# Two bf16 parts of the row maxima made by ScalarE and VectorE, picks before their copy, and a new order of steps, in an eight-core two-layer kernel

## The chip, the cores and the metric

The kernel runs on the 8 cores of one Trainium2 chip, each with one sequence of 512 tokens of 128 features; the cores share nothing. A core has TensorE (matmuls, into eight PSUM banks of 128x512 float32), VectorE, ScalarE, GpSimd and SP, which here only issues transfers. Each works through its own list of instructions in order, and they meet at semaphores. The time is device microseconds of the slowest core, here the median of three runs.

## What is computed

Two layers, each `x = x + s * g`. The parts that the change and the prediction touch:

```python
xn = _layernorm(x)
# layer 0
s = mamba2_block(xn)                 # conv taps and in-projection, scan by chunks, MLP with gelu
h = xn + attention(rmsnorm(xn))      # 16 heads of 8 features, softmax, on 512 tokens
logits = rmsnorm(h) @ gate_w.T       # 8 experts, top 2
g = silu(h + sum_e we[:, e] * expert_e(rmsnorm(h)))
x = x + s * g
# layer 1
xn = _layernorm(x)
s = linear_attention(xn)             # q, k of unit length, no softmax
aff = xn @ centroids.T
assign = argmax(aff)                 # each token goes to one of 8 experts
alpha = sigmoid(aff[assign])
g = silu(alpha * expert_assign(xn) + (1 - alpha) * xn)
x = x + s * g
```

## The kernel before

**One list of steps for all engines.** `strands()` (L99) lists the steps of each part of the work in their own order: `k` fillers that keep TensorE busy, `a` the start and the attention, `x` the expansion of q and k, `m` the row maxima, `s` the Mamba block, `o` and `b` what follows the attention, `e` the 8 experts for each half of the tokens, `l` the second layer, `f` its routed experts. The string `WEAVE` (L91) says, letter by letter, from which strand the next step comes, and `order()` (L180) merges them. Every engine then walks the same merged list and does its share of each step, if it has one: TensorE by the table at L868, ScalarE at L1058, VectorE at L1497, GpSimd at L1653. So the string sets the order on each queue, and an instruction that waits holds all that stands behind it on its engine. PSUM banks are given out along the same list, seven in a ring (L176), and a step waits until the last user of its bank has read it (`bank_free`, L439). SP issues its transfers in an order of its own (L388 to L427); nothing in the string moves them, only the semaphores they wait for.

**Start.** TensorE runs fillers (L571) until the input is normalised; "norm" turns it (L436), "q, k, v" projects it (L531 to L535). q and k are split into three bf16 parts, and "expand" (L451) spreads them by selection matmuls (L465) for eight pairs of heads. For the Mamba block GpSimd multiplies the convolution taps into the in-projection ("taps", L1589, three products) as soon as the table of the taps, `pack_w` (L392), is there; TensorE's step "in" c (L589, eight matmuls) waits for product c.

**Row maxima.** The softmax takes the maximum of each row of scores off inside the score matmul. For that, "max" n (L470) makes 128 rows of scores (L477), 64 times, and VectorE reduces each over 512 keys (L1127). After every eighth, "turn max" g turns the eight columns of maxima (L482); there are eight such groups. ScalarE writes the first bf16 part, negated (`first_part`, L886), VectorE the remainder (`remainder`, L1133), GpSimd the second and the third part (`max_parts`, L1538 and L1539). VectorE's remainder of group g waits for GpSimd's third part of group g - 1. SP waits for the third part, stores the three parts to memory (L398), waits for that, and loads them back as three more rows of q (L404). "score" 8g, the first one of the group (L487, L497), waits for that load. ScalarE takes the exponentials (L901), "values" (L501, L511) multiplies with v, "turn out" turns the result, and VectorE normalises it. When a half is whole, "turn att", "attention out" (L553, with VectorE's sums and statistics at L1184 to L1101) and "norm 3" (VectorE L1192, TensorE L542) lead to the experts.

**Mamba.** "seg", "xtok" (GpSimd's four products for each chunk, L1558 to L1568), "grow" (L608, VectorE L1222 and L1224) and "y" (L616, L618, VectorE L1231 and L1232, GpSimd L1574 and L1575) stand between the attention's steps.

**Experts.** "gate" and "up" (L689), "down" (L724) for 16 pairs of half and expert. ScalarE takes the silu (L1001), VectorE the product (L1302) and the weighted sum (L1314). In the second half gate and up use banks 0 to 3 in turn and every down bank 4, so a down waits until VectorE has taken the one before:

```python
gate_bank = lambda u: bank(("gate", u)) if u < E else PS[u % 2]
down_bank = lambda u: bank(("down", u)) if u < E else PS[4]
```

**Routing.** After the last down, a chain leads through VectorE's sums, "silu 0", "residual", GpSimd's inverse roots, "norms", "turn xn" (L736) and "affinity" (L746, VectorE L1340) to the pick of each token's expert (L1345), its one-hot form, and "ranks" (L798 to L803), which says where each token goes; "sort" gathers tokens by matmul. 14 filler steps ("keep routing", L578) stand in TensorE's list beside the chain. Behind it come eleven blocks of routed experts (L849, L864), the gather of their results by GpSimd ("home"), the share of the overflow blocks ("spill back" L818, "back" L1486), the second layer's attention output (L788, VectorE L1386) and "output" (L1494, L1495).

Of the kernel before, what the change touches and what calls it, by code (L numbers as in the profile page):

```python
# [18 lines left out]
ALU = mybir.AluOpType  # L19
ACT = mybir.ActivationFunctionType  # L20
# [10 lines left out]
E, TOPK = 8, 2  # L31
# [17 lines left out]
NH = 2  # L49
TH, JH = T // NH, NT // NH  # L50

GROUPS = NH * NG
MAXES = GH * JH

# [22 lines left out]

# [12 lines left out]

WEAVE = """kkkkkkkkkakakkakkkxkxmmxmmxmmxsxmmksmmmmmsmmmmsmxxmmmssssmmmammsksskmmamammssmasamsammksaaamammaaamaamaammaaaa  # L91
amosmaaamsaaammamaassmasmamaaasaaammaasamaammaamaomaamaoosmmmabsaamamaasmmsaasmaamamabsaaaaaaaabmmaaaaamessseb
ebeeseoaaaaaeeaoaaaaeoaaasesoesebeseebeseesbeeeeeeseeebebsleeleeeleleeeeeleeeeeeeeflelfflfllfffllflfffffflffff
fllflfffflfffflffffflffffffffffffffffffffffffflfff"""

# [3 lines left out]
def strands():  # L99

    a = [("a", "stats"), ("a", "norm"), ("a", "q, k, v")]
# [8 lines left out]
    m = []  # L110
# [17 lines left out]
    for h in range(NH):  # L128
        l += [(step, h) for step in ("silu 0", "residual")] + [("q, k, v", h - 1)][:h]
        l += [(step, h) for step in ("norms", "turn xn", "affinity", "one-hot", "bias 2")]  # L130
# [19 lines left out]
    f += [(step, h) for step in ("back", "output") for h in range(NH)]  # L150
    return {"a": a, "k": front, "o": o, "b": halves, "x": x, "m": m, "s": s, "e": e, "l": l, "f": f}

# [35 lines left out]
def build(nc, x, pack_f, pack_s, pack_a, pack_w, pack_b, pack_c, b2, out):  # L188
    ORDER = order()
    with ExitStack() as ctx:  # L190
# [180 lines left out]
        up_bank = lambda u: bank(("up", u)) if u < E else PS[2 + u % 2]  # L371
        down_bank = lambda u: bank(("down", u)) if u < E else PS[4]

# [56 lines left out]
        def _(pe):  # L430
# [8 lines left out]
            def bank_free(use):  # L439

                if use in FREED:
                    signal, count = FREED[use]
                    pe.wait_ge(S[signal], count)
                return bank(use)
# [270 lines left out]
            def down(u):  # L715
                e = u % E
                pe.wait_ge(S["hid"], u + 1)
                if u < E:
                    bank_free(("down", u))
                elif u > E:  # L720
                    pe.wait_ge(S["eacc"], JH * u)
                for j in range(JH):
                    for c in range(2):
                        ins = mmul(chunk(down_bank(u), j), chunk(hid[:, u % 3, c], j), chunk(C["ew2T"], 2 * e + c),  # L724
                                   start=(c == 0), stop=(c == 1))
                ins.then_inc(S["ed_ps"], 1)
# [35 lines left out]

            def project_1(h):
                for j in range(JH * h, JH * (h + 1)):

                    if j == 1 or j == NT - 1:
                        pe.wait_ge(S["qkv"], j - j // JH)
                    mmul(PS[Q_BANK(j)][:, 0:3 * D], chunk(xn1T, j), C["wqkv"], start=True, stop=True
                         ).then_inc(S["qkv_ps"], 1)
# [109 lines left out]
        def _(act):  # L879
            A = nc.scalar.activation  # L880

            def first_part(g):
                act.wait_ge(S["tr_mx"], g + 1)
                if g:
                    act.wait_ge(S["m_store"], 16 * g)
                A(mpart[:, 0, :], bank(("turn max", g))[0:MAXES, 0:P], ACT.Copy, scale=-1.0  # L886
                  ).then_inc(S["m1"], 1)

            def expand(g):
# [177 lines left out]
        def _(dve):  # L1067
# [61 lines left out]
            def remainder(g):  # L1129
                dve.wait_ge(S["m1"], g + 1)  # L1130
                if g:
                    dve.wait_ge(S["m3"], g)
                V.scalar_tensor_tensor(mrem[:, :], bank(("turn max", g))[0:MAXES, 0:P], -1.0, mpart[:, 0, :],  # L1133
                                       ALU.mult, ALU.subtract).then_inc(S["mr"], 1)

            def normalise(g):
# [200 lines left out]
            def affinity(h):  # L1337
# [5 lines left out]
                best(tiles)  # L1343
                V.tensor_copy(tw[:, 0, own], top[:, own, 0]).then_inc(S["topf"], 1)
                V.tensor_tensor(picked[:, own, :], bc(C["iota"], JH), wide(topf[:, own, 0]), ALU.is_equal  # L1345
                                ).then_inc(S["picked"], 1)
                dve.wait_ge(S["picked"], h + 1)

# [160 lines left out]
        def _(pool):  # L1509
# [23 lines left out]

            def max_parts(g):
                pool.wait_ge(S["mr"], g + 1)
                if g:
                    pool.wait_ge(S["m_store"], 16 * g)
                link(G.tensor_copy(mpart[:, 1, :], mrem[:, :]))  # L1538
                G.tensor_tensor(mpart[:, 2, :], mrem[:, :], mpart[:, 1, :], ALU.subtract).then_inc(S["m3"], 1)  # L1539
                pool.wait_ge(S["m3"], g + 1)  # L1540

            def stage_a(step):
# [101 lines left out]
            def layer1(step):  # L1644
                if step == "inverse lengths":
# [6 lines left out]

            does = {"a": stage_a, "attention out": attention_out, "turn max": max_parts, "xtok": weigh, "y": outcome, "s": mamba,  # L1653
                    "residual": residual, "l": layer1, "f": routing, "home": come_back}
# [79 lines left out]
```

## Time and profile before

| what | before |
|---|---|
| runs | 200.37, 200.98, 201.25 us; median 200.98 |
| the profiled execution | 200.45 us |
| its span, slowest core (core 1) | 198.5 us |
| spans of the eight cores | 196.3 to 198.5 us |
| TensorE, its weight loads | 185.4 us (93%), 127.5 us (64%) |
| VectorE, ScalarE, GpSimd | 132.0 us (66%), 115.8 us (58%), 57.3 us (29%) |

Times in the trace count from the span's first instruction, on the slowest core. Busy time of TensorE takes in the modelled ends of pipelined matmuls. A row of a timeline has the start, the time taken, the engine, the line, the operation with what it writes and reads, how many neighbours were merged, and in brackets the idle time of the engine before it with what ended it.

### The profile page before, as it was taken

How to read it: one execution, taken by the hardware profiler on the slowest of the kernel's cores; microseconds unless marked ns; L12 is line 12 of the kernel's file. 1: busy time of each engine (PE TensorE's matmuls, PEld its weight loads, DVE VectorE, ACT ScalarE, POOL GpSimd, SP SyncE). 2: the span in 40 equal slices, each digit the busy share in tenths (PEclk: the TensorE clock that was granted, in tenths of full speed). 3: DMA queues.
4: the chain of work that ended last, by engine and by line, in shares of the span. 5: the costliest groups of instructions: out<-in, count | busy, mean ns of one | idle time of the engine just before them, and what ended most of it. 6: DMA issues, size and time to landing. Idle time of an engine off the chain costs nothing. (4 is left out here: it accounts for less than half of the span.)

```text
span 198.5 us, 3881 instructions; the slowest of 8 cores (196.3 to 198.5 us)
## 1 busy us (share of the span) xinstructions
PE 185.4 (93%) x1379; PEld 127.5 (64%) x1379; DVE 132.0 (66%) x390; ACT 115.8 (58%) x234; POOL 57.3 (29%) x86
## 2 busy tenths in 40 slices
PE   6999999999999999899999999999989987999860
PEld 2442534644443665497787889999854877899760
DVE  3467857778889998649555436867566886376245
ACT  0368616878998666893989996232211266264510
POOL 0507101677489263430220100030011062300510
PEclk9999999999999999999999999999999999999997
DMA  7899563404134123013000000000000003200111
GB/s 116 268 352 332 183 177 97 125 1 130 13 119 125 20 109 94 35 15 116 0 0 5 0 0 0 3 2 0 0 0 3 0 26 101 61 28 30 39 26 53
DMA packets 7138, 13.94 MB, mean 70 GB/s; under 512 B 872, under 2 KB 5328, under 8 KB 6864
## 3 DMA queue, kind: packets, MB, share of 16 engines
q1 hardware_dynamic: 6864, 13.17, 22.7%
q0 software_dynamic: 256, 0.52, 0.9%
q8 instruction: 11, 0.18, 0.3%
q14 instruction: 7, 0.06, 0.1%
HBM read 11.88 MB, written 1.82 MB: 69 GB/s over the span
## 5 line engine op out<-in xcount | busy, mean ns | idle before, releaser
L1127 DVE TENSOR_REDUCE mx<-ps 128x1 f32<-128x512 f32 x64 | 40.2, 681 | 5.5 <-PE ps L477 5.2
L901 ACT ACTIVATE pr<-ps 128x512 f32<-128x512 f32 x64 | 34.2, 615 | 5.6 <-PE ps L497 5.2
L689 PE MATMUL ps<-h,tab_b 128*128 128x256 f32 x128 | 32.3, 384 | 0.0
L689 PEld LDWEIGHTS ps<-h,tab_b 128*128 128x128 f32 x128 | 22.4, 190 | 3.1 <-issue 1.1
L1302 DVE TENSOR_TENSOR keys<-tab_w,ps 128x512 f32<-128x512 f32 x16 | 11.0, 686 | 15.9 <-ACT tab_w L1001 14.8
L571 PE MATMUL ps<-still 128*128 128x512 bf16 x68 | 18.9, 411 | 1.8 <-DVE still L1151 1.8
L1001 ACT ACTIVATE tab_w<-ps 128x512 f32<-128x512 f32 x16 | 9.4, 596 | 14.9 <-PE ps L689 14.8
L724 PEld LDWEIGHTS ps<-tab_b,keys 128*128 128x128 f32 x128 | 16.4, 191 | 1.9 <-issue 1.2
L724 PE MATMUL ps<-tab_b,keys 128*128 128x128 f32 x128 | 17.0, 276 | 0.0
L511 PE MATMUL ps<-pr,vext 128*9 128x256 f32 x256 | 16.6, 380 | 0.0
L477 PE MATMUL ps<-keys,qx 64*128 64x512 bf16 x64 | 15.4, 381 | 0.0
L497 PE MATMUL ps<-qx,keys 64*128 64x256 bf16 x128 | 15.3, 271 | 0.0
L1050 ACT ACTIVATE pr<-ps,tab_c 128x128 f32<-128x128 f32 x32 | 9.1, 367 | 6.4 <-PE ps L849 6.4
L571 PEld LDWEIGHTS ps<-still 128*128 128x128 bf16 x68 | 6.5, 107 | 9.6 <-issue 3.8
L1314 DVE SCALAR_TENSOR_TENSOR hb<-ps,we,hb 128x128 f32<-128x128 f32 x32 | 9.7, 344 | 2.3 <-PE ps L724 1.7
L589 PE MATMUL ps<-before,tab_w 128*128 128x512 f32 x24 | 11.1, 605 | 0.0
L1529 POOL TENSOR_SCALAR smB<-mvB 128x2 f32<-128x2 f32 x2 | 0.4, 222 | 35.6 <-DVE mvB L1089 35.6
L511 PEld LDWEIGHTS ps<-pr,vext 128*9 128x9 f32 x256 | 5.6, 90 | 7.3 <-issue 2.9
L864 PE MATMUL ps<-tab_c,pr 128*128 128x128 f32 x64 | 8.5, 275 | 1.1 <-DVE pr L1472 1.1
L1472 DVE COPY pr<-ps 128x128 f32<-128x128 f32 x11 | 3.2, 289 | 9.6 <-PE ps L864 6.9
L849 PE MATMUL ps<-tab_b,tab_c 128*128 128x128 f32 x64 | 8.6, 278 | 0.7 <-DVE tab_b L1463 0.7
L477 PEld LDWEIGHTS ps<-keys,qx 64*128 64x128 bf16 x64 | 4.4, 93 | 6.9 <-issue 4.6
(275 smaller groups left out, 358.2 us busy)
## 6 DMA issues: line engine op xcount, KB each, us to landing
tab_c<-pack_c SPq DMA_DIRECT2D x7, 600.5 KB
tab_b<-pack_b SPq DMA_DIRECT2D x1, 3072.0 KB, 21.3
tab_a<-pack_a SPq DMA_DIRECT2D x1, 1302.5 KB, 10.3
tab_w<-pack_w SPq DMA_DIRECT2D x1, 768.0 KB, 12.4
xs_scratch<-zeros SPq DMA_DIRECT2D x1, 704.0 KB, 5.7
tab_c<-pack_c SPq DMA_DIRECT2D x1, 600.0 KB
ys_scratch<-pr SPq DMA_DIRECT2D x8, 64.0 KB, 1.5
tab_s<-pack_s SPq DMA_DIRECT2D x1, 384.5 KB, 6.2
```

The source lines that it names most:

```text
L477: mmul(bank_free(("max", n))[:, :], qx[own, g, j * P:(j + 1) * P], kx[own, g, :], start=True, stop=True).then_inc(S["mx_ps"], 1)
L497: ins = mmul(to[:, TH * (k % 2):TH * (k % 2 + 1)], kx[own, h // 2, k * P:(k + 1) * P], qx[own, h // 2, TH * half:TH * (half + 1)], start=T ...
L511: ins = mmul(PS[O_BANK][32 * i:32 * i + DH + 1, at_column:at_column + TH], vext[:, 2 * kp + k, GH * (g % NG) + i, :], pr[:, GH * (v % 2) + ...
L571: mmul(to[:, :], still[:, 0:P], still[:, :], start=True, stop=True)
L589: ins = mmul(to[:, :], taps[:, c, k, :], before[:, k:k + T], start=(k == 0), stop=(k == TAPS - 1))
L689: ins = mmul(to[:, c * TH:(c + 1) * TH], chunk(w, 2 * e + c), h3[:, h * TH:(h + 1) * TH], start=True, stop=True)
L724: ins = mmul(chunk(down_bank(u), j), chunk(hid[:, u % 3, c], j), chunk(C["ew2T"], 2 * e + c), start=(c == 0), stop=(c == 1))
L901: A(pr[:, GH * (u % 2) + i, :], bank(("score", n))[:, :], ACT.Exp, scale=float(DH) ** -0.5).then_inc(S["ex"], 1)
L1001: A(sa_flat[:, u % 2, :], gate_bank(u)[:, :], ACT.Silu).then_inc(S["sa"], 1)
L1127: V.tensor_reduce(mx[:, half, h, j:j + 1], bank(("max", n))[:, :], AX.X, ALU.max).then_inc(S["mx"], 1)
L1302: V.tensor_tensor(hid[:, u % 3], sa[:, u % 2], up_bank(u)[:, :].rearrange("p (c t) -> p c t", c=2), ALU.mult).then_inc(S["hid"], 1)
L1314: V.scalar_tensor_tensor(hb[:, j, :], chunk(down_bank(u), k), we[:, j, e:e + 1], hb[:, j, :], ALU.mult, ALU.add).then_inc(S["eacc"], 1)
```

## The change

The second and third bf16 part of each group's maxima go from GpSimd to ScalarE and VectorE: ScalarE, after its first part, waits for VectorE's remainder and copies it to bf16; VectorE, after its remainder, waits for that copy and subtracts. VectorE's wait for the third part of the group before goes. In "affinity", the pick comes before the copy of the largest affinity. The last "down" gets bank 0 and waits for ScalarE to have read that bank instead of for VectorE's last sum. "q, k, v" of the first half becomes a strand of its own and waits for the turned norms. And the string is a new one.

```diff
 GROUPS = NH * NG
+LAST = NH * E - 1
...
-WEAVE = """kkkkkkkkkakakkakkkxkxmmxmmxmmxsxmmksmmmmmsmmmmsmxxmmmssssmmmammsksskmmamammssmasamsammksaaamammaaamaamaammaaaa
...
+WEAVE = """kkkkkkkakkakkaskksxssmmxmmxxmmmmkssmsmmmmksxxmmkkmmxkkmmmsammssmammmxskmaammsmaamamaamsamamsasmmaaamasammmsmas
...
-        l += [(step, h) for step in ("silu 0", "residual")] + [("q, k, v", h - 1)][:h]
+        l += [(step, h) for step in ("silu 0", "residual")]
...
-    return {"a": a, "k": front, "o": o, "b": halves, "x": x, "m": m, "s": s, "e": e, "l": l, "f": f}
+    return {"a": a, "k": front, "o": o, "b": halves, "x": x, "m": m, "s": s, "e": e, "l": l, "q": [("q, k, v", 0)], "f": f}
...
-        down_bank = lambda u: bank(("down", u)) if u < E else PS[4]
+        down_bank = lambda u: bank(("down", u)) if u < E else PS[0 if u == LAST else 4]
...
+                elif u == LAST:
+                    pe.wait_ge(S["sa"], LAST)
                 elif u > E:
                     pe.wait_ge(S["eacc"], JH * u)
...
             def project_1(h):
+                pe.wait_ge(S["xn1T"], h + 1)
...
                   ).then_inc(S["m1"], 1)
+                act.wait_ge(S["mr"], g + 1)
+                A(mpart[:, 1, :], mrem[:, :], ACT.Copy).then_inc(S["m2"], 1)
...
                 dve.wait_ge(S["m1"], g + 1)
-                if g:
-                    dve.wait_ge(S["m3"], g)
                 V.scalar_tensor_tensor(mrem[:, :], bank(("turn max", g))[0:MAXES, 0:P], -1.0, mpart[:, 0, :],
                                        ALU.mult, ALU.subtract).then_inc(S["mr"], 1)
+                dve.wait_ge(S["m2"], g + 1)
+                V.tensor_tensor(mpart[:, 2, :], mrem[:, :], mpart[:, 1, :], ALU.subtract).then_inc(S["m3"], 1)
...
                 best(tiles)
-                V.tensor_copy(tw[:, 0, own], top[:, own, 0]).then_inc(S["topf"], 1)
                 V.tensor_tensor(picked[:, own, :], bc(C["iota"], JH), wide(topf[:, own, 0]), ALU.is_equal
                                 ).then_inc(S["picked"], 1)
+                V.tensor_copy(tw[:, 0, own], top[:, own, 0]).then_inc(S["topf"], 1)
...
-            def max_parts(g):
-                pool.wait_ge(S["mr"], g + 1)
-                if g:
-                    pool.wait_ge(S["m_store"], 16 * g)
-                link(G.tensor_copy(mpart[:, 1, :], mrem[:, :]))
-                G.tensor_tensor(mpart[:, 2, :], mrem[:, :], mpart[:, 1, :], ALU.subtract).then_inc(S["m3"], 1)
-                pool.wait_ge(S["m3"], g + 1)
```

The two strings, spelled out where they differ most (steps of TensorE and what they stand beside):

```
before, the start:  9 fillers, stats, filler, norm, 2 fillers, q k v, 3 fillers, expand 0, filler, expand 1, max 0, max 1,
  expand 2, max 2, max 3, expand 3, max 4, max 5, expand 4, taps, expand 5, max 6, max 7, filler, dt, turn max 0,
  max 8 to 11, in 0, max 12 to 15, in 1, turn max 1, expand 6, expand 7, max 16 to 18, in 2, softplus, z, ...
after, the start:   7 fillers, stats, 2 fillers, norm, 2 fillers, q k v, taps, 2 fillers, dt, expand 0, in 0, in 1, max 0,
  max 1, expand 1, max 2, max 3, expand 2, expand 3, max 4 to 7, filler, in 2, softplus, turn max 0, z, max 8 to 11, ...
before, the last group: ... attention out 0, y 3, score 47, values 10, score 48 to 51, values 11, outputs 5, norm 3 0, max 62,
  max 63, score 52 to 55, values 12, turn max 7, gate 0, ..., gate 2, turn out 4, score 56 to 59, values 13, ...
after, the last group:  ... max 63, score 48 to 50, y 2, score 51, turn max 7, values 11, attention out 0, outputs 5, score 52,
  y 3, score 53 to 55, values 12, norm 3 0, turn out 4, turn out 5, score 56 to 59, values 13, ..., score 63, gate 0, ...
before, the routing: gate 15, up 15, down 14, filler, one-hot 0, down 15, bias 2 0, 2 fillers, silu 0, filler, residual,
  q k v 0, 3 fillers, norms, turn xn 1, filler, affinity 1, 3 fillers, ranks, ...
after, the routing:  gate 15, up 15, down 14, one-hot 0, down 15, bias 2 0, filler, silu 0, 2 fillers, residual,
  q k v 0, filler, norms, 2 fillers, turn xn 1, 2 fillers, affinity 1, 3 fillers, ranks, ...
```

From there on the lists differ in three places: "bias 2" 1 comes before the first routed "up", "diagonal" before "v.k.o", and "back" 1 before the second layer's "attention out".

## Rows read from the trace of the kernel before

**Rows 1.** Busy time by stretch: us of PE, PEld, DVE, ACT, POOL; clock; DMA

```profile
16.00:85.00 69.00, 68.01 (x577) 34.03 (x576) 55.87 (x124) 52.23 (x110) 34.54 (x50) 1.00 0.36 107
85.00:143.00 58.00, 58.00 (x406) 49.68 (x404) 35.31 (x139) 38.17 (x60) 6.97 (x12) 1.00 0.04 12
```

**Rows 2.** The timeline of VectorE, maxima and remainders

```profile
16.20 5.03 DVE L1127 TENSOR_REDUCE mx<-ps 128x1 f32<-128x512 f32 x8 [1.23 <-PE ps L477]
...
22.17 0.28 DVE L1133 SCALAR_TENSOR_TENSOR mrem<-ps,mpart 8x128 f32<-8x128 f32 x1 [0.44 <-ACT mpart L886]
...
84.82 0.28 DVE L1133 SCALAR_TENSOR_TENSOR mrem<-ps,mpart 8x128 f32<-8x128 f32 x1 [1.14 <-ACT mpart L886]
```

**Rows 3.** The waits: who for whom, us in total, times, the longest

```profile
DVE mrem L1133 <- ACT mpart L886: 6.9, 7, 2.2
...
DVE mx L1127 <- PE ps L477: 5.2, 7, 1.3
```

**Rows 4.** The timeline of TensorE, expand 0, max 0, in 0

```profile
13.43 1.07 PE L465 MATMUL ps<-keys,tab_s 32*128 32x512 bf16 x6
...
15.78 0.39 PE L477 MATMUL ps<-keys,qx 64*128 64x512 bf16 x2
...
22.03 3.70 PE L589 MATMUL ps<-before,tab_w 128*128 128x512 f32 x8
```

**Rows 5.** The timeline of TensorE, from attention out 0 to turn max 7

```profile
76.36 0.71 PE L553 MATMUL ps<-tab_a,hB 128*128 128x128 f32 x4
...
78.50 1.05 PE L511 MATMUL ps<-pr,vext 128*9 128x256 f32 x16
...
80.03 1.05 PE L511 MATMUL ps<-pr,vext 128*9 128x256 f32 x16
81.60 0.44 PE L542 MATMUL ps<-tab_f,att 128*128 128x128 f32 x2 [0.52 <-DVE att L1192]
...
82.20 0.60 PE L497 MATMUL ps<-qx,keys 64*128 64x256 bf16 x8
...
83.74 0.27 PE L482 MATMUL ps<-tab_f,mx 128*8 128x128 f32 x1
```

**Rows 6.** The timeline of GpSimd: taps, third part, a chunk's product

```profile
15.26 3.95 POOL L1589 TENSOR_TENSOR tab_w<-tab_w,tab_a 128x512 f32<-128x512 f32 x3 [6.83 <-DMA tab_w<-pack_w]
...
22.94 0.42 POOL L1539 TENSOR_TENSOR mpart<-mrem,mpart 8x128 bf16<-8x128 f32 x1
...
59.67 1.27 POOL L1566 TENSOR_TENSOR av<-lex,gm 128x512 f32<-128x512 f32 x1
```

**Rows 7.** Busy time of VectorE alone: attention out 0, y 3, norm 3 0

```profile
77.80:81.60 3.80, 3.45 (x13) 1.00 0.44 154
```

**Rows 8.** The timeline of VectorE, the pick, and the end

```profile
153.01 0.17 DVE L1344 COPY tw<-top 128x2 f32<-128x2 f32 x1
153.09 0.17 DVE L1345 TENSOR_TENSOR picked<-tab_a,topf 128x16 bf16<-128x16 f32 x1
...
193.47 0.69 DVE L1386 TENSOR_TENSOR keys<-ps,tab_c 128x512 f32<-128x512 f32 x1 [0.28 <-PE ps L788]
```

**Rows 9.** The timeline of ScalarE, the first part of group 0

```profile
21.89 0.25 ACT L886 ACTIVATE mpart<-ps 8x128 bf16<-8x128 f32 x1
```

**Rows 10.** The timeline of TensorE, filler, one-hot 0 and down 15

```profile
143.04 0.61 PE L571 MATMUL ps<-still 128*128 128x512 bf16 x2
143.48 0.38 PE L754 MATMUL ps<-tab_f,wf 128*8 128x128 f32 x2
143.88 1.13 PE L724 MATMUL ps<-tab_b,keys 128*128 128x128 f32 x8
```

**Rows 11.** The page's first line

```profile
span 198.5 us, 3881 instructions; the slowest of 8 cores (196.3 to 198.5 us)
```

**Rows 12.** One line's instructions (L1222): shortest, median, longest ns; first, last start

```profile
L1222 DVE TENSOR_TENSOR stmp<-state,ec x3: 533/572/734, 58.4 to 62.8; 64x256 f32<-64x256 f32 x3
```

More of the change, by code:

```diff
@@ L89 @@
     "dve_chain pool_chain").split()
-WEAVE = """kkkkkkkkkakakkakkkxkxmmxmmxmmxsxmmksmmmmmsmmmmsmxxmmmssssmmmammsksskmmamammssmasamsammksaaamammaaamaamaammaaaa
-amosmaaamsaaammamaassmasmamaaasaaammaasamaammaamaomaamaoosmmmabsaamamaasmmsaasmaamamabsaaaaaaaabmmaaaaamessseb
-ebeeseoaaaaaeeaoaaaaeoaaasesoesebeseebeseesbeeeeeeseeebebsleeleeeleleeeeeleeeeeeeeflelfflfllfffllflfffffflffff
-fllflfffflfffflffffflffffffffffffffffffffffffflfff"""
+WEAVE = """kkkkkkkakkakkaskksxssmmxmmxxmmmmkssmsmmmmksxxmmkkmmxkkmmmsammssmammmxskmaammsmaamamaamsamamsasmmaaamasammmsmas
+maasmaasmamaaoamamamaaaaammaamaamasomaamaasammsamaamaaamaammaooamamaabsamaaamamamaammsmaaasamabaassasaaabooaaa
+aaaaaasaeebaaaoebseeeoeseebeebeeeesbeeseeeeesssebesesebeelseeeeleeeeeleeleeleeeeeelelflfflqflfflfflfffffflffff
+lflflfffflfffflfffffflffffffffffffffffffffffffflff"""
 CP = -(-sum(PACK_C.values()) // GROUPS)
@@ L1651, in layer1 @@
                         pool.wait_ge(S["qkn"], k + 1)
-            does = {"a": stage_a, "attention out": attention_out, "turn max": max_parts, "xtok": weigh, "y": outcome, "s": mamba,
+            does = {"a": stage_a, "attention out": attention_out, "xtok": weigh, "y": outcome, "s": mamba,
                     "residual": residual, "l": layer1, "f": routing, "home": come_back}
```

2 rows, old and new, of the table SIGNALS are left out of this document.

## The prediction, made before the changed kernel ran

> **What bounds the kernel now.** I read the page first, then the busy time by stretch, the waits, and the timelines of the engines around the changed steps. TensorE is the engine to follow: in the two long stretches it is busy 68.0 of 69 us and 58 of 58 us, at a granted clock of 1.00, the 2.4 GHz level [rows 1]. A busy TensorE can hide short waits, because ends of matmuls are modelled; so I go by starts. The reader should see two regimes. From 85 to 143 us nothing keeps TensorE waiting: VectorE is busy 35.3 of 58 us [rows 1], and only TensorE's own list counts. From 16 to 85 us VectorE has 55.9 us of work in 69 us [rows 1], 64 reductions of some 0.61 us for the most part (eight in a row take 5.03 us [rows 2]); its idle 13.1 us are named nearly in full: 6.9 us wait for ScalarE's first part and 5.2 us for scores of TensorE [rows 3]. There the two engines wait for each other in turn.
>
> All times of the change hang on two marks on TensorE's list: the first max score, now at 15.78 us [rows 4], and the last turn of maxima, "turn max" 7, now at 83.74 us [rows 5]. It needs all 64 reductions, so it can't come before VectorE is through. Behind it TensorE runs its list without VectorE as a bound, and the end follows at a fixed distance.
>
> **The front of the new order.** The steps "in" 0 and 1 now stand ahead of the first max score. "In" 0 waits for GpSimd's first product of the taps. GpSimd starts those when the table of the taps has landed, at 15.26 us, and three take 3.95 us [rows 6], so the first is ready at about 16.55 us. The new order moves no transfer of that table and nothing that GpSimd has to do before it, so this time stays. TensorE has nothing else to do between "expand" 0, which starts at 13.43 us [rows 4] and is pushed back by the 1 us step "dt", and 16.55 us: about 1.9 us of idling, where the old order had expands and scores. Each "in" is eight matmuls of 3.70 us together with the last one's end [rows 4]; what follows starts about 0.2 us before that end (an estimate), so two of them take 7.0 us: the first max score comes at 23.5 us, and VectorE's first reduction at 23.9 us instead of 16.20 us [rows 2]. VectorE loses 7.7 us at the front.
>
> **What VectorE has to do from there to the last remainder.** It has 55.9 us of work now [rows 1]. In the new order "attention out", "norm 3" and the last "y" of that stretch come after the mark: 3.45 us less [rows 7]; "dt" comes before it: 0.35 us less (an estimate, two instructions of the size of those of 0.17 us [rows 8]). Added are the subtractions of the third part, seven before the last remainder. The nearest row is the remainder itself, 0.28 us for the same 8x128 tile [rows 2]; the far ends are GpSimd's 0.42 us for the same subtraction [rows 6] and 0.17 us of a tiny VectorE copy [rows 8]. I take 0.28: 2.0 us (1.2 to 2.9). Work: 55.9 - 3.8 + 2.0 = 54.1 us.
>
> Then its idle time, called I. Between remainder and subtraction VectorE now stands in a wait for ScalarE's copy: 0.26 us like the first part (0.25 us [rows 9]), plus about 0.03 us on each side, as between the first part's end at 22.14 us and the remainder at 22.17 us [rows 2, 9]: 0.32 each, 2.2 us in seven. The wait for the first part, about 0.9 us each now (6.9 us in seven [rows 3]), mostly disappears: in six groups of the new order another VectorE step (softplus, "B.C", "grow", "turn out", "y") stands between the last reduction and the remainder and covers it. Groups 1 and 2 have none: 1.8 us. Small gaps that no wait explains were 1.0 us and stay. I = 5.0 us; that TensorE is late with scores as it was, 5.2 us [rows 3], I expect to be nearly gone, since it has less to do before the mark. With I the last remainder starts at 23.9 + 54.1 - 0.3 + 5.0 = 82.7 us, against 84.82 us [rows 2], and "turn max" 7 about as much earlier: 2.1 us.
>
> **What then has to be paid back.** The steps that went behind the mark cost TensorE the same there: "attention out" and "y" 2.0 us (76.36 to 78.50, less a score), "values" 11 1.05, "norm 3" 0.4, four scores and "values" 12 1.55 (82.20 to 83.74) [rows 5]: 4.9 us. The 0.52 us for which "norm 3" waits for VectorE [rows 5] go along: 0.5 us. Everything else behind the mark is the same set of steps in TensorE's list, in slightly other places.
>
> **The routing chain.** The last "down" now has a bank of its own and follows "one-hot" 0 directly. The filler pair at 143.04 us, ahead of "one-hot" at 143.48 and "down" at 143.88 us [rows 10], goes behind it, so the chain of sums, norms and affinity starts about 0.5 us sooner; two fillers before "affinity" 1 instead of one give 0.1 to 0.2 us back. Picked before the copy saves the distance of the two, 0.08 us [rows 8]; the copy's readers, ScalarE's tanh and the one-hot, get it 0.2 us later, behind fillers. The number of fillers, 34, stays. At the end, "back" 1 before "attention out" fills 0.28 us in which VectorE waits for TensorE [rows 8]. Together 0.6 us gained (0 to 1.0). "q, k, v" 0 as a strand of its own lands in the same place among its neighbours on VectorE, and its new wait for the turned norms asks for what "affinity" 0 has waited for: nothing.
>
> **GpSimd's share.** It loses eight pairs of instructions; in the first group the pair was through at 23.36 us, 1.2 us behind the start of the remainder [rows 2, 6]; ScalarE and VectorE will need about 1.0 us for the same way to SP's store instead of 1.2 us, and more is saved where GpSimd was busy with products. No score waits for that load now, so this buys nothing but room for the order. ScalarE has 52.2 us of work in the stretch [rows 1] and gets eight copies, 2.1 us; queued behind each are the exponentials of the scores, which free TensorE's banks.
>
> **The sum.** 7.7 at the front, less 9.8 (by which VectorE's way to the last remainder is shorter), plus 4.9 and 0.5, less 0.6: +2.7 us. As a formula: the change costs I - 2.3 us. The profiled execution took 200.45 us, 1.95 us more than its span [rows 11]; the median of the runs shown is 0.53 us above it. Its core has the taps at 15.26 us, the others at up to 16.0; the core that was 0.4 us shorter and gets them 0.7 us later becomes the slowest: +0.3. 200.98 + 3.0 = 204.0 us.
>
> **A rule against the change.** Whether VectorE and GpSimd get in each other's way over SBUF, the rows show only faintly. VectorE's three products of two SBUF tiles, between 58.4 and 62.8 us, took 0.53, 0.57 and 0.73 us [rows 12], while GpSimd was at products of up to 1.27 us beside them [rows 6]: 0.2 us of spread. So I charge the new subtraction nothing for GpSimd, and 0.2 us in each of the four groups that fall among those products for the far end. The Trainium skill (SBUF — State Buffer, "SBUF: two separate sides") says that a VectorE instruction with two SBUF inputs and a GpSimd instruction that reads SBUF lock each other out for a whole instruction. By that rule the four subtractions could each wait as long as one product: up to 5 us more in all.
>
> **Rivals.** *Faster:* VectorE is never idle, I = 0: 2.3 us less, 198.7 us; it decides from I under 1.3 us. For it: the order puts work before six remainders. Against it: the copy between remainder and subtraction can't be covered, which is 2.2 us of I alone. Chance 0.12. *No change:* I of 1.3 to 3.3, only the waits for the copy left: 201 us. Chance 0.18. *ScalarE becomes the bound:* after its first part it stands in order until VectorE reaches the remainder, which now lies behind other VectorE work; at the 0.9 us that VectorE waited the other way, eight holds are 7 us, and 52.2 + 2.1 + 7 us, less the exponentials that went behind the mark, comes level with VectorE's 59 us. The exponentials come late and TensorE's scores wait: 3 us more, 207 us. Chance 0.15. *The port lock:* 204 to 209 us, by products of 1.27 us [rows 6] in four groups. Chance 0.05. The forecast, VectorE's late start not made good, has 0.50.
>
> **Numbers.** About 0.5%, 1 us, is what a measurement of this kernel can tell from no change. Faster 0.12, within 0.5% 0.18, slower 0.50 + 0.15 + 0.05 = 0.70. The range runs from 200.6, in the no-change case, to 207.0, ScalarE's holds; left out are the faster rival and the dearest port lock. The likeliest case alone: 202.8 to 205.5, from subtractions of 0.17 us and a routing gain of 1.0 us to 0.42 us and none.
>
> **What would show it.** Right: "in" 0 starting at 16.5 us after idle time that the taps end, the first reduction near 24 us, the last remainder near 82.7 us, VectorE busy above 90% from 33 us on, "gate" 0 some 8.5 us behind the last turn. Wrong: a first reduction before 20 us, "turn max" 7 before 79 us, or exponentials of which most wait for nothing while scores wait for banks. Clock levels below 1.00 after the idle at 14.7 us would make it worse than all this.

## The result and the profile after

The changed kernel takes 209.53 us (median of 4 runs, 208.90 to 210.31) against 201.02 us before on the same chip: 1.0427 times as long, 95% interval 1.0402 to 1.0453. Slower was forecast, by 3 us; it is 8.5. The chip ran some kernels of the experiments with part of its cores (for one, fill_front, with all eight) at a lower clock from end to end; of those kernels only the cores that were spared are read, stage by stage, and no time is compared.

The page of the changed kernel, its slowest core:

```profile
span 207.0 us, 3857 instructions; the slowest of 8 cores (205.1 to 207.0 us)
...
PE 191.9 (93%) x1376; PEld 129.5 (63%) x1379; DVE 134.3 (65%) x398; ACT 108.1 (52%) x235; POOL 51.6 (25%) x70
...
PEclk9996999999999999999999799999999999999997
```

TensorE's share is the same 93%, of 8.5 us more: it was busy longer with the same work. The row of its clock says where: two dents, at the fourth slice and the 23rd (and one in the last, which the kernel before shows too). The mean clock of two cores:

```profile
core 4: 207.0 us, clock 0.978
...
core 7: 205.1 us, clock 0.993
```

**The front**, TensorE's timeline on core 4, where [rows 4] stood before (start, duration, work, idle time ahead of it):

```profile
13.96 0.82 PE L466 MATMUL ps<-keys,tab_s 32*128 32x512 bf16 x6
16.12 8.80 PE L590 MATMUL ps<-before,tab_w 128*128 128x512 f32 x16 [1.35 <-POOL tab_w L1587]
24.86 0.39 PE L478 MATMUL ps<-keys,qx 64*128 64x512 bf16 x2
...
32.02 0.27 PE L483 MATMUL ps<-tab_f,mx 128*8 128x128 f32 x1
```

"In" 0 waits 1.35 us for the taps, where 1.9 us was foreseen; but the sixteen matmuls of "in" 0 and 1 take 8.8 us where sixteen of the size in [rows 4] would take 7.0. The busy time by stretch on this core (the granted clock is the value after the five engines):

```profile
16.00:17.00 1.00, 0.88 (x2) 0.49 (x3) 0.00 (x0) 0.83 (x1) 0.95 (x1) 1.00 0.91 270
17.00:18.00 1.00, 1.00 (x3) 0.39 (x2) 0.00 (x0) 0.00 (x0) 0.92 (x2) 0.51 0.88 270
...
20.00:21.00 1.00, 1.00 (x3) 0.29 (x2) 0.00 (x0) 0.00 (x0) 0.00 (x0) 0.79 1.10 369
21.00:22.00 1.00, 1.00 (x4) 0.47 (x3) 0.00 (x0) 0.47 (x1) 0.00 (x0) 1.00 0.82 319
```

From 17 to 20.5 us TensorE runs at 1.2 GHz instead of 2.4, called half clock below. Five of the eight cores show this, and go from "in" 0 to the first max score in 8.68 to 8.73 us; cores 0, 5 and 7 keep 1.00 and need 7.04.

**VectorE up to the last reduction**, core 4: its timeline, what it waited for from 25.2 to 85.3 us (total, times, longest), and GpSimd's timeline, against [rows 2, 3]:

```profile
25.28 2.48 DVE L1133 TENSOR_REDUCE mx<-ps 128x1 f32<-128x512 f32 x4 [9.78 <-PE ps L478]
...
34.52 0.28 DVE L1140 TENSOR_TENSOR mpart<-mrem,mpart 8x128 bf16<-8x128 f32 x1 [0.38 <-ACT mpart L893]
...
41.20 0.96 DVE L1140 TENSOR_TENSOR mpart<-mrem,mpart 8x128 bf16<-8x128 f32 x1 [0.38 <-ACT mpart L893]
...
80.64 4.40 DVE L1133 TENSOR_REDUCE mx<-ps 128x1 f32<-128x512 f32 x7
```

```profile
DVE mx L1133 <- PE ps L478: 10.2, 3, 9.8
DVE mpart L1140 <- ACT mpart L893: 2.6, 7, 0.4
DVE mrem L1137 <- ACT mpart L890: 2.2, 4, 0.7
DVE yg L1237 <- PE ps L619: 0.8, 1, 0.8
```

```profile
37.63 4.39 POOL L1599 TENSOR_TENSOR av<-tab_a,dts 128x512 f32<-128x512 f32 x4 [18.97 <-DVE dts L1266]
```

The new subtraction takes 0.28 us alone, and 0.96 us where GpSimd (last fence) is at its products: it ends at 42.16 us, just behind the last of them at 42.02.

**Behind the mark**, TensorE around the second "norm 3" and VectorE and GpSimd beside it (core 4):

```profile
85.29 0.27 PE L483 MATMUL ps<-tab_f,mx 128*8 128x128 f32 x1
...
111.83 1.03 PE L690 MATMUL ps<-h,tab_b 128*128 128x256 f32 x4
113.72 0.66 PE L437 MATMUL ps<-tab_f,un 128*128 128x128 f32 x4 [0.86 <-DVE un L1285]
115.21 0.44 PE L543 MATMUL ps<-tab_f,att 128*128 128x128 f32 x2 [0.84 <-DVE att L1198]
115.49 1.41 PE L690 MATMUL ps<-h,tab_b 128*128 128x256 f32 x4
116.69 1.92 PE L727 MATMUL ps<-tab_b,keys 128*128 128x128 f32 x8
```

```profile
112.55 1.11 DVE L1285 TENSOR_SCALAR un<-x,mv,sm 128x128 f32<-128x128 f32 x4
113.57 1.58 DVE L1198 TENSOR_SCALAR att<-hb,sm 128x128 f32<-128x128 f32 x2
```

```profile
113.81 1.27 POOL L1614 TENSOR_TENSOR x<-x,tab_a 128x512 f32<-128x512 f32 x1 [1.73 <-DVE un L1285]
```

TensorE idles twice, 1.70 us in all, in the stretch where nothing kept it waiting before [rows 1]; and then eight matmuls of a "down" take 1.92 us instead of 1.05. The granted clock there (same columns):

```profile
114.00:116.00 2.00, 1.16 (x9) 0.87 (x8) 1.16 (x1) 1.09 (x2) 1.07 (x1) 1.00 0.00 0
116.00:118.00 2.00, 2.00 (x10) 1.82 (x9) 0.69 (x1) 0.16 (x1) 0.00 (x0) 0.50 0.03 8
118.00:120.00 2.00, 2.00 (x9) 1.74 (x9) 0.61 (x2) 0.03 (x1) 0.00 (x0) 0.65 0.00 0
```

Six cores show it (12.51 us from "norm 2" to "gate" 8), cores 2 and 7 don't (10.85).

### The profile page after: what moved, and what is told of

Read it like the earlier page. It is cut to its first block and busy times, and to the rows that moved or that the text cites. A ratio compares the mean times of both kernels' runs of the same rounds, so it can differ in the third digit from the quotient of the medians.

```text
span 207.0 us, 3857 instructions; the slowest of 8 cores (205.1 to 207.0 us)
## 1 busy us (share of the span) xinstructions
PE 191.9 (93%) x1376; PEld 129.5 (63%) x1379; DVE 134.3 (65%) x398; ACT 108.1 (52%) x235; POOL 51.6 (25%) x70
## 5 line engine op out<-in xcount | busy, mean ns | idle before, releaser
L1133 DVE TENSOR_REDUCE mx<-ps 128x1 f32<-128x512 f32 x64 | 39.7, 676 | 10.3 <-PE ps L478 10.2
L690 PEld LDWEIGHTS ps<-h,tab_b 128*128 128x128 f32 x128 | 23.2, 195 | 3.0 <-issue 0.5
L727 PEld LDWEIGHTS ps<-tab_b,keys 128*128 128x128 f32 x128 | 17.5, 200 | 1.7 <-issue 1.0
L727 PE MATMUL ps<-tab_b,keys 128*128 128x128 f32 x128 | 17.7, 284 | 0.0
L478 PE MATMUL ps<-keys,qx 64*128 64x512 bf16 x64 | 17.2, 382 | 0.4 <-DVE mx L1133 0.3
L498 PE MATMUL ps<-qx,keys 64*128 64x256 bf16 x128 | 17.4, 272 | 0.0
L590 PE MATMUL ps<-before,tab_w 128*128 128x512 f32 x24 | 12.4, 673 | 1.3 <-POOL tab_w L1587 1.3
L590 PEld LDWEIGHTS ps<-before,tab_w 128*128 128x128 f32 x24 | 5.1, 214 | 7.8 <-issue 7.6
L498 PEld LDWEIGHTS ps<-qx,keys 64*128 64x128 bf16 x128 | 6.7, 94 | 5.0 <-issue 2.5
```

The costliest lines, as they stand in the source:

```text
L478: mmul(bank_free(("max", n))[:, :], qx[own, g, j * P:(j + 1) * P], kx[own, g, :], start=True, stop=True).then_inc(S["mx_ps"], 1)
L498: ins = mmul(to[:, TH * (k % 2):TH * (k % 2 + 1)], kx[own, h // 2, k * P:(k + 1) * P], qx[own, h // 2, TH * half:TH * (half + 1)], start=T ...
L590: ins = mmul(to[:, :], taps[:, c, k, :], before[:, k:k + T], start=(k == 0), stop=(k == TAPS - 1))
L690: ins = mmul(to[:, c * TH:(c + 1) * TH], chunk(w, 2 * e + c), h3[:, h * TH:(h + 1) * TH], start=True, stop=True)
L1133: V.tensor_reduce(mx[:, half, h, j:j + 1], bank(("max", n))[:, :], AX.X, ALU.max).then_inc(S["mx"], 1)
```

## The experiments

On all cores that are read, a kernel's TensorE stages agree to 0.05 us where there is no half clock (parts_back: to 0.3 us), so a stage is a sharp measure. Below are the times between the starts of TensorE's matmuls of two steps; "mark" is turn 7, "ranks" the first matmul of that step, and (h) means with a stretch of half clock in it.

| kernel | turn 0 to mark | mark to "down" 14 | "down" 14 to ranks | median us, ratio to before (95%) |
|---|---|---|---|---|
| before | 62.46 | 58.30 | 11.28 | 201.02 |
| changed | 53.26 | 65.63; 67.29 (h) | 10.52 | 209.53, 1.0427 (1.0402 to 1.0453) |
| parts_old_order, parts_old_again | 66.24 | 58.43 | 11.28 | |
| no_parts_old | 62.77 | 58.31 | 11.28 | 201.79, 1.0029 (1.0016 to 1.0041) |
| parts_back | 56.8 to 57.4 (h) | 66.44 to 66.73; 68.11 (h) | 10.52 | |
| no_parts_new | 51.33 | 65.63 | 10.52 | 207.91, 1.0341 (1.0307 to 1.0375) |
| norm_moved | 53.26 | 64.81 | 10.52 | 207.92, 1.0335 (1.0319 to 1.0351) |
| bias_late | 53.26 | 64.57 | 10.52 | |
| fill_extra | 53.26 | 64.81 | 10.52 | 206.19, 1.0256 (1.0238 to 1.0274) |
| all_three | 51.33 | 64.81 | 10.52 | 205.17, 1.0215 (1.0177 to 1.0254) |
| tail_old | 62.46 | 58.30 | 10.52 | 200.04, 0.9954 (0.9926 to 0.9983) |
| tail_y_late | 62.09 | 58.24 | 10.52 | |

**The parts alone, in the old order (parts_old_order, parts_old_again).** Edit to the kernel before:

```
 first_part:  +  act.wait_ge(S["mr"], g + 1); A(mpart[:, 1, :], mrem, Copy).then_inc(S["m2"], 1)
 remainder:   +  dve.wait_ge(S["m2"], g + 1); V.tensor_tensor(mpart[:, 2, :], mrem, mpart[:, 1, :], subtract)
 GpSimd:      -  max_parts
```

> The kernel before with one part of the change alone: second and third part of the maximum on ScalarE and VectorE, in the old order. Theory 'VectorE bound': each of seven groups ahead of the last turn of maxima adds to VectorE a subtraction (0.28 us alone, 0.4 to 0.97 us beside GpSimd) and a wait for ScalarE's copy (0.38 us), 0.66 to 0.8 us together, 4.6 to 5.6 us in all; VectorE and TensorE stand close in the old order up to that turn, so most of it shows: turn 7 at 86 to 89 us instead of 83.7, time 203.5 to 206. Rival 'room on VectorE': the old order's waits for ScalarE's first part and for scores (12 us) take it in; turn 7 within 1 us of 83.7, time 200.5 to 202.

> The kernel before with the later parts of the maximum on ScalarE and VectorE, in the old order, once more, since in the first run four cores were disturbed; on the four others the last turn of maxima came 3.6 to 4.1 us late and the end 4 us. If VectorE's added work and waits hold TensorE: 204.6 to 205.6. Rival 'room on VectorE': 200.5 to 202.

On all ten spared cores of the two runs the mark comes 3.8 us later after turn 0 (66.24 against 62.46), and nothing is given back behind it. There is no room on VectorE in the old order.

**The parts back on GpSimd, in the new order (parts_back).** The changed kernel with the third hunk of the edit above undone.

> The changed kernel with both later parts of the maximum back on GpSimd, new order kept. Theory 'VectorE bound': the first reduction stays at 24 to 25 us, VectorE gets 4.6 to 5.6 us back up to the last turn of maxima, until TensorE's own list is next: turn 7 2 to 3 us earlier than 85.3, time 206.5 to 207.5. Rival 'GpSimd late': the parts queue behind GpSimd's products of 1.0 to 1.3 us, remainders and scores wait for them, and nothing is gained: 209 to 211. Rival 'order alone': the parts never mattered, 209.5 and turn 7 unmoved.

The second reading holds, and more: 3.5 to 4.1 us later than with ScalarE and VectorE. GpSimd's and TensorE's timelines on core 6:

```profile
65.70 0.68 POOL L1572 TENSOR_TENSOR xtok<-xtok,tab_a 128x256 f32<-128x256 f32 x1
66.45 0.28 POOL L1542 CAST mpart<-mrem 8x128 bf16<-8x128 f32 x1
```

```profile
66.86 0.65 PE L609 MATMUL ps<-xw,xtok 128*64 128x256 f32 x2
70.17 0.39 PE L498 MATMUL ps<-qx,keys 64*128 64x256 bf16 x1 [2.66 <-DMA qx<-m_scratch]
```

```profile
70.00:76.00 6.00, 5.83 (x34) 3.64 (x38) 3.49 (x8) 2.46 (x5) 1.06 (x2) 0.50 0.60 163
```

The parts of a group stand behind all of GpSimd's products; their store and load come late, and a score waits 2.66 us for them (2.66 to 2.96 on the six spared cores). Some 7 us of half clock follow on all six (last fence, granted clock 0.50). Both lie ahead of the mark; how much of the 3.5 to 4.1 us each one costs wasn't measured apart. The new order needs the parts off GpSimd.

**No later parts at all (no_parts_new, no_parts_old).** The parts' instructions are left out, zeros are stored.

> The changed kernel without the second and third part of the maximum: ScalarE's copy and VectorE's subtraction are left out, zeros stand in their place. From turn 0 to turn 7 the changed kernel takes 53.27 us on every core. If the parts hold TensorE there: 50.8 to 51.8 us, and the time falls by as much, to 207.0 to 208.0. If TensorE's list alone sets it: 53.0 or more, 209.3.

> The kernel before without the second and third part: GpSimd's two instructions for each group are left out, zeros in their place. If GpSimd's parts lie beside other work there, as the prediction took it: turn 0 to turn 7 stays at 62.4 to 62.5 us, 200.9 to 201.2. If they hold something up (a remainder that waits for the part before, a score that waits for its load): 61.5 us or less, 200 or less.

In the new order the parts cost 1.93 us up to the mark, though they take 5.7 us of VectorE there: seven subtractions of 0.44 us and 2.6 us of waiting. So most of what VectorE does in that stretch isn't on the path to the mark. In the old order GpSimd's parts cost nothing; without them it was even 0.3 us slower, for a reason that stays open.

**The taps' products among the max scores (in_late, late_norm).** Order only: `in` 0 to 2 moved behind max 11, 15 and 17, and softplus, z and rates with them; late_norm also has the edit of norm_moved.

> The changed kernel with the three steps of the taps' product ('in' 0 to 2) put back among the max scores, as the order before has them; all else as changed. Theory 'late start of VectorE': first max score at 15.8 us instead of 23.4 to 25.9, no idle TensorE at 15 us and no half clock behind it; VectorE is then done some 8 us earlier, and TensorE's own list up to the last turn of maxima is next (85.3 less 1.35 idle, 1.7 clock and 1 of stalls): turn 7 at 81 to 82.5 us, time 205 to 206.5. The two waits of 0.86 us at 'norm 2' and 'norm 3' near 112 us and the half clock behind them stay. Rival 'the parts hold everything': turn 7 at 84 us or later, time 208 to 209.5.

> The changed kernel with the three 'in' steps among the max scores as before, and without the long waits near 112 us. VectorE starts 8 us earlier than in the changed kernel. Theory 'TensorE's list': the early start brings nothing, turn 2 at 46 to 47 us and turn 7 at 84.5 to 85.5 again; only the half clock at 17 us is saved, 206 to 207. Rival 'late start of VectorE', the forecast's step: turn 7 at 81 to 82.5 us, 203 to 204.

This separates the forecast's main step from the rest. VectorE and TensorE of late_norm, core 4, and VectorE's busy time from its first reduction to the mark, there and on core 7 of the changed kernel (busy time, clock, DMA):

```profile
16.28 2.48 DVE L1133 TENSOR_REDUCE mx<-ps 128x1 f32<-128x512 f32 x4 [0.58 <-PE ps L478]
```

```profile
84.95 0.27 PE L483 MATMUL ps<-tab_f,mx 128*8 128x128 f32 x1
```

```profile
16.28:84.95 68.67, 52.47 (x114) 0.98 0.35 106
```

```profile
24.02:84.02 60.00, 52.69 (x114) 1.00 0.29 87
```

VectorE starts 7.7 us earlier than on core 7 of the changed kernel, and the mark comes at 84.95 instead of 84.02: with the same work VectorE stands idle for 16.2 us instead of 7.3. The clock isn't alike: core 4 has half clock from 17.25 to 21.0 us here, core 7 of the changed kernel has none at the front. That can have cost half of the stretch, 1.9 us, at most (an estimate); without it the mark would come at 83.1 us at the earliest, 0.9 us sooner and not 7.7. The expectation that the half clock would be saved missed: TensorE idled 0.90 us ahead of the first max score, and the half clock came on all four spared cores. In_late says the same: half clock on all six spared cores, and the mark at 84.8 to 85.4 us on the three with the shortest stretch of it, later than its expectation. So the early start of VectorE brings 0.9 us at most here: the products have to be done ahead of the mark wherever they stand.

**The two waits near 112 us (norm_moved, bias_late).**

```
 norm_moved, VectorE's list:  ("s", "norm 2") moved ahead of ("attention out", 1)
 norm_moved, all engines:     ("norm 3", 1) moved behind ("down", 4)
 bias_late, GpSimd, "bias 2": +  pool.wait_ge(S["un3"], NT)
```

> The changed kernel with the two waits near 112 us taken out: VectorE scales the rows of 'norm 2' ahead of 'attention out' 1 instead of behind it, and 'norm 3' 1 comes after 'down' 4. Theory 'lost time of TensorE adds up': the 1.7 us of idling go, and with them the half clock that follows them (1.65 us from 'norm 2' to 'gate' 8 on all cores but two): 'norm 2' to 'gate' 8 shrinks from 12.5 to 9 us, the end comes 3.3 to 3.7 us earlier, 205.8 to 206.3. Rival: what was late is late elsewhere ('gate' 8 or 'logits' 1 waits) or the clock falls at another place: 208 or more.

> The changed kernel with one wait on GpSimd: the addition of 'bias 2' starts when VectorE has scaled the rows of 'norm 3' 1, not beside it. Theory 'lock between VectorE and GpSimd': both scalings take 0.28 us, VectorE has them done at the time TensorE comes, its wait of 0.84 us goes, and 'norm 2' to 'gate' 8 falls from 10.85 (without half clock) to 9.9 to 10.1 us on such cores; the time falls by 0.8 to 2.5 us, by how many cores still show the half clock: 207.0 to 208.7. Rival 'VectorE merely late': the second scaling still takes over 1 us, the wait stays, 209.5.

Norm_moved gains 1.6 us, not 3.3 to 3.7: the half clock goes on all eight cores, the wait at "norm 2" too, but one of 1.09 us is left at "norm 3". Bias_late names the cause of that second wait. TensorE and VectorE, core 0:

```profile
112.47 0.66 PE L437 MATMUL ps<-tab_f,un 128*128 128x128 f32 x4 [0.86 <-DVE un L1285]
112.96 0.38 PE L543 MATMUL ps<-tab_f,att 128*128 128x128 f32 x2
```

```profile
111.31 1.10 DVE L1285 TENSOR_SCALAR un<-x,mv,sm 128x128 f32<-128x128 f32 x4
112.33 0.48 DVE L1198 TENSOR_SCALAR att<-hb,sm 128x128 f32<-128x128 f32 x2
```

With GpSimd's addition behind them the two scalings of "norm 3" take 0.48 us instead of 1.58, and TensorE's wait at "norm 3" is gone; "norm 2" to "gate" 8 takes 9.79 us on the four spared cores, without half clock. VectorE had been held by GpSimd, for 1.1 us.

**The clock at the front (fill_extra, fill_norm).** Filler pairs ahead of `in` 0, on top of norm_moved: three added, or four moved there from later places.

> The changed kernel without the long waits near 112 us, with three more pairs of filler matmuls ahead of 'in' 0 (added, none taken from later places). Theory 'idling brings the half clock': 'in' 0 and 1 take 7.0 us on all eight cores, where half of them showed 8.5 to 8.7 without the fillers, and nothing is given back later: 205.8 to 206.4, against 207.9 with the norms moved alone. Rival: some cores show 8.5 all the same: 207.5 or more.

> The changed kernel without the long waits near 112 us, and with four pairs of filler matmuls ahead of 'in' 0. Theory 'clock': without idling at 15 us 'in' 0 and 1 take 7.0 us on all cores (8.5 to 8.7 on half of them in the run with the norms moved alone), and the slowest core gains 1.5 to 2.5 us on that run's 207.9: 205.4 to 206.4. Rival: the clock falls there without idling too, or the fillers push 'in' 0 back: 207.5 to 208.5.

```profile
15.57 1.24 PE L572 MATMUL ps<-still 128*128 128x512 bf16 x5 [0.16 <-issue]
16.65 7.03 PE L590 MATMUL ps<-before,tab_w 128*128 128x512 f32 x16
```

With added fillers (core 0 above) seven of eight cores take 6.96 to 7.04 us for "in" 0 and 1, one 8.27, and the time is 1.7 us below norm_moved's, as expected. On one of the seven, core 7, the half clock only came sooner, from 15.0 to 18.75 us, and "in" 0 starts at 18.59 us instead of 16.2 to 17.4. Both cores with half clock, and no other, had waited over 0.8 us for another table, ahead of "dt" (TensorE, core 7):

```profile
13.94 1.03 PE L633 MATMUL ps<-tab_a,before 128*128 128x4 f32 x8 [0.93 <-DMA tab_a<-pack_a]
```

With moved fillers (fill_norm) "in" 0 and 1 take 6.96 to 7.04 us on all four spared cores, but core 0 had waited 0.87 us ahead of "dt" and had half clock from 15.0 to 18.5 us. Cores 0 and 1 had it at 39 us, between turn 0 and turn 1, where three of the fillers were missing now: turn 0 to turn 2 takes 15.43 and 18.56 us there, 15.05 on the two others. Fill_front, the same four fillers moved in the changed kernel itself, left no core to read.

**The table of the taps sooner (taps_first, both_waits).** One wait on SP: the expert weights are issued when the taps' table has landed. Both_waits has norm_moved too.

> The changed kernel with one wait on the transfer queue: the 3 MB of expert weights, not needed before 90 us, are issued when the taps' table has landed, so that it doesn't share the way with them. The table lands some 2 us earlier, GpSimd's first product is ready before TensorE has done 'expand' 0, and the idle 1.35 us and the half clock behind it go. Theory 'lost time of TensorE adds up': 1.4 + 1.7 us earlier, 206.1 to 206.7, first max score at 21.6 to 22.4 us on all cores. Rival 'given back': as with 'in' put late, stalls for VectorE up to turn 2 take the 1.4 back and only the clock's 1.7 stays: 207.6 to 208.

> The changed kernel with both of the edits above. If lost time of TensorE adds up: 202.5 to 203.2, clock 1.00 throughout, and what is left over the kernel before is 2 us of stalls for VectorE up to the last turn of maxima. If the two overlap or are given back: 204.5 to 206.

Missed. GpSimd's products still began at 14.4 to 15.4 us (14.7 to 15.8 in the changed kernel), TensorE idled 0.9 to 1.6 us, three cores of eight had half clock at the front: 210.2 us, 1.0473 (1.0419 to 1.0527); both_waits 207.4, 1.0305 (1.0273 to 1.0336), half a microsecond below norm_moved, with intervals that overlap. So the transfer behind it isn't what holds that table; what does wasn't followed further.

**The sum (all_three).** no_parts_new, norm_moved and fill_extra together; the later parts are left out.

> The changed kernel without second and third part, without the long waits near 112 us and with the three added filler pairs. If the terms add up: 209.5 less 2.0 (parts), 2.5 (norms and their half clock), 1.7 (half clock at the front): 203.0 to 204.0; the 2 to 3 us that are left over the kernel before are TensorE waiting for the taps and longer changes between its steps. If they hide each other: 205 or more.

205.17, above the expectation. No core shows half clock ahead of the last two microseconds, and each stage has exactly the value of its own experiment; so the stages add up, but the time of the slowest core doesn't: cores 1 and 3 take some 2 us more behind the ranks in most runs, before too, waiting ahead of the third expert's down and of the last spilled block; in the changed kernel, where they came late with half clock, they didn't, but cores 5 and 7 did. Why the wait comes and goes stays open.

**The tail alone, and more (tail_old, tail_norm3, tail_y_late).** The kernel before with the change's bank, pick and order from "down" 14 on; then `norm 3` 0 moved behind max 63; then, in its place, GpSimd's products of the last `y` behind the scalings of `norm 3` 0.

> The kernel before with the change's last part alone: the order from the last 'down' steps on, that step's own bank, 'picked' ahead of the copy. Theory: the time from 'down' 14 to the ranks shrinks by 0.5 to 0.75 us, as the changed kernel shows it (10.54 us later at 'down' 14, 9.79 at the ranks), and all of it reaches the end: 200.2 to 200.6. Rival: the end waits for transfers of the sorted rows, which come as late as before, or what the ranks gain was a wait of the new order: 200.9 to 201.1.

> The kernel before with the change's last part alone (200.04 in its own run), and 'norm 3' 0 put behind the two last max scores, so that TensorE does these 0.4 us of work while VectorE scales its rows. Theory: the 0.52 us of waiting at 81.1 us go, turn 7 comes 0.4 to 0.6 us earlier: 199.4 to 199.7. Rival: 'gate' 0 then waits for ScalarE's copy of the turned rows, or the last two scores wait for banks: 200.0 to 200.4.

> The kernel before with the change's last part alone, and GpSimd's products of the last 'y' behind the scalings of 'norm 3' 0. Theory 'lock': the first scaling takes 0.28 us instead of 0.86, TensorE's wait of 0.52 us ahead of 'norm 3' 0 goes, turn 0 to turn 7 falls from 62.46 to 61.9 us, and the end comes 0.5 us earlier: 199.4 to 199.7. Rival: turn 7 waits for the last reductions anyway and nothing moves: 200.0.

Tail_old takes 200.04 us, 0.5% less than the kernel before, with an interval that ends just below 1. The stage shows it more sharply than the time. TensorE, core 1, against [rows 10]:

```profile
142.30 1.05 PE L727 MATMUL ps<-tab_b,keys 128*128 128x128 f32 x8
143.19 0.38 PE L757 MATMUL ps<-tab_f,wf 128*8 128x128 f32 x2
143.41 1.06 PE L727 MATMUL ps<-tab_b,keys 128*128 128x128 f32 x8
```

No filler stands ahead of the last "down", and the ranks come 0.76 us sooner, on every core. Tail_norm3 went the wrong way (63.78 us or more to the mark):

```profile
81.60 1.29 DVE L1131 TENSOR_REDUCE mx<-ps 128x1 f32<-128x512 f32 x2 [1.07 <-PE ps L478]
82.81 0.47 DVE L1196 TENSOR_SCALAR att<-hb,sm 128x128 f32<-128x128 f32 x2
```

A step is moved on every engine: VectorE's scalings now stand behind two reductions that TensorE feeds late, and TensorE waits 1.77 us for them. Tail_y_late takes the wait of 0.52 us [rows 5] away at its source. VectorE and GpSimd of the kernel before, core 1, then VectorE of tail_y_late, core 4:

```profile
80.49 1.06 DVE L1192 TENSOR_SCALAR att<-hb,sm 128x128 f32<-128x128 f32 x2
```

```profile
80.53 0.73 POOL L1574 TENSOR_TENSOR yg<-yg,xtok 128x256 f32<-128x256 f32 x1
```

```profile
80.81 0.48 DVE L1196 TENSOR_SCALAR att<-hb,sm 128x128 f32<-128x128 f32 x2
```

With GpSimd's products put behind them both scalings take 0.28 us, and the mark comes 0.37 us sooner.

## Why the prediction was wrong

The forecast put the span 2.7 us up. Starts of TensorE's steps, core 4 after less core 1 before, give +1.55 at the mark, +8.99 from there to "down" 14, -0.76 to the ranks, -1.12 to the last matmuls: 8.66. Against the forecast:

| term | forecast | measured |
|---|---|---|
| mark (turn 7), without half clock | -2.1 | -0.14 |
| half clock at the front | 0 | 1.69 |
| work moved behind the mark | 5.4 | 5.41 |
| waits at "norm 2" and "norm 3" | 0 | 0.86 + 1.06 |
| half clock behind them | 0 | 1.66 |
| routing and tail | -0.6 | -0.76 and -1.12 |

(1.69 is 8.73 less 7.04; 5.41 is 64.57 less the 0.86 that bias_late still waits, less 58.30; 1.06 is 65.63 less 64.57; 1.66 is 67.29 less 65.63. The -1.12 is the choice of cores and no gain of the change: core 1 before has two of the waits told under all_three, core 4 after has one; without them it is 37.02 us from the ranks to the last block of matmuls in both kernels.)

**What was right.** "In" 0 at 16.1 to 17.2 us behind idle time that the taps end, the first reduction at 24 us where the clock held, the moved work, the gain of the routing chain, and that GpSimd's parts had cost nothing. VectorE was busy 88% from 33 us to the mark, a little under the 90% named as a sign.

**The step that failed first** is the frame of "What bounds the kernel now": that turn 7 hangs on VectorE, which "loses 7.7 us at the front". Late_norm gave VectorE these 7.7 us, VectorE's idle time rose by 8.9, and the mark came no sooner (0.9 us at most with its half clock taken out); no_parts_new took 5.7 us of waits and work from VectorE ahead of it and gained 1.93. So TensorE's list is the bound there too, for the most part, and VectorE adds short waits. What the new front costs lies in TensorE's list: 1.35 us without work and the clock after it. How much the 1.35 us alone would give back stays open, as late_norm lost 2.2 us of TensorE in two other waits. The terms of VectorE were off as well: its idle up to the mark was 7.3 us, not 5.0 (2.6 for the copy, 2.2 for the first part, 1.2 for TensorE, the rest small gaps), and the subtraction took 0.44 us, not 0.28.

**The second** is "behind it TensorE runs its list without VectorE as a bound". In the new order "attention out" 1 stands ahead of "norm 2" on VectorE's list, and 1.92 us of waiting came up where I looked for none. With VectorE's "norm 2" put first the wait there went (norm_moved); the one at "norm 3" was GpSimd's hold on the scaling (bias_late).

**The third** is the clock. The prediction named it as what "would make it worse than all this" and charged nothing; on four of the eight cores it cost 3.35 us, the largest term.

**The rule weighed** came out against me. I charged the subtraction 0.2 us in four groups at the far end, nothing in the sum, and gave the lock 0.05. In the changed kernel the subtractions lost 1.25 us to GpSimd's products in three of eight groups (0.96, 0.70 and 0.42 us instead of 0.28), less than the rule's 5 us; but the scaling at "norm 3" 1 lost 1.1 us on TensorE's path, and the 0.52 us at "norm 3" 0 [rows 5], which I read as VectorE being late, was such a hold too, as tail_y_late shows. The Trainium skill (SBUF — State Buffer, "SBUF: two separate sides") says that a VectorE instruction in a 2-port mode or with two SBUF inputs and a GpSimd instruction lock each other out, and that whichever starts first has the shared ports for its whole length. The traces agree, as far as they tell (the starts of two of the pairs lie within 0.04 us): the held instruction ends 0.07 to 0.15 us behind GpSimd's, and the remainder, which reads PSUM beside one SBUF tile, took 0.28 us in every group, GpSimd busy or not. At "norm 3" 0 of the changed kernel it went the other way: the scaling, which starts 0.03 us ahead of GpSimd's product by the profile, took 0.28 us, and the product 0.83 instead of 0.73.

## What to carry over

On a list of steps shared by all engines, find what bounds by starting one engine early or taking its work out, not by how busy it is: a late start of an engine that isn't the bound costs nothing, an idle microsecond of the one that is costs itself and perhaps the clock. Before moving a step, look on every engine at what it is moved past, and at which GpSimd instruction will run beside VectorE's SBUF work on the critical path. A piece of a change that helps by itself, here the last bank and the tail's order, is worth running alone.

## What the hardware showed that I had not expected

- Idle time of TensorE brings half clock, but not every time. Ahead of "in" 0, 0.7 to 2.3 us of idling were followed by half clock on 28 of 50 spared cores of seven kernels, at much the same idle times (in the changed kernel after 1.33, 1.35, 1.56, 1.66 and 2.18 us, not after 1.36, 1.59 and 1.83). With fillers there it came on 3 of 20 cores, the three that had idled 0.84 to 0.93 us ahead of "dt"; none of the other 17 idled for more than 0.81 us at one place. In in_late and late_norm it came on all ten spared cores, behind 0.90 us of idling ahead of the first max score (1.69 on one). The waits of 0.86 and 0.84 us at the norms were followed by it on 11 of 36 cores; with either wait taken away on none of 44, though 0.86 or 1.09 us of idling stayed. The Trainium skill (TensorE: Matmul & The Clock Gate, Part 1 on the clock gate) says that how many matmuls run at the low level differs from run to run of one kernel; here cores of one run differ in whether the low level comes at all.
- A VectorE scaling of one 128x128 SBUF tile can take 1.385 us instead of 0.28 beside a single GpSimd addition of 1.27 us.
